# Moving SiLU steps, one read-out group and a bank drain between rounds of a scan kernel on eight cores

## The edit

Five things move; no operation is added or taken away.

- POOL's product with C in round 4 is that of group 0, where it was that of group 1. Its drained copies come in iteration 2 in place of iteration 1 of round 4, and the first part of the softplus of the next round and its second projection in iteration 3 in place of 2, in this round.
- In round 0 POOL makes the rest of the first delta (four operations of about 0.6 us) after drive 4, where it was after drive 3.
- The SiLU product of the first gate moves on POOL from round 3, group 3, to round 6, group 3.
- The bound of the second gate moves from round 6, group 3, to round 7, group 0; its three steps on ACT from round 6, groups 9 to 11, to round 7, groups 1 to 3; and its product from round 7, group 3, to group 8.
- The gating of pair 0 moves from round 7, group 0, to group 1.

```diff
-POOL_READS = ((), (), (), (0,), (1,), (0,), (), (3, 5, 7, 9))
+POOL_READS = ((), (), (), (0,), (0,), (0,), (), (3, 5, 7, 9))
@@ GpSimd, pair() @@
-                        if head and (st, g) == (0, 3):
+                        if head and (st, g) == (0, 4):
                             head_rest_of_delta()
...
-                        if not head and (st, g) == (3, 0):
+                        if not head and (st, g) == (3, 1):
                             gated(i - 1)
...
-                        if head and (st, g) == (3, 3):
+                        if last and (st, g) == (2, 3):
                             silu(SILU_OF_GATE[0], z_out[0])
-                        if last and (st, g) == (2, 3):
+                        if last and (st, g) == (3, 0):
                             bound(SILU_OF_GATE[1], z_out[1])
-                        if last and (st, g) == (3, 3):
+                        if last and (st, g) == (3, 8):
                             silu(SILU_OF_GATE[1], z_out[1])
@@ ScalarE, pair() @@
-                        if g == 1:
-                            if st == 0 and not head:
-                                drain(i - 1, True)
-                            if st == 2:
-                                drain(i, False)
+                        if (st, g) == (0, 2) and not head:
+                            drain(i - 1, True)
+                        if (st, g) == (2, 1):
+                            drain(i, False)
                         if ahead:
-                            if g == 2:
+                            if g == (3 if st == 0 and not head else 2):
                                 softplus(P1, k1, 0)
...
-                        if last and st == 2 and g >= 9:
-                            sigmoid_step(2, g - 9)
+                        if last and st == 3 and 1 <= g <= 3:
+                            sigmoid_step(2, g - 1)
@@ TensorE, pair() @@
+                        if (st, g) == (0, 2) and not head:
+                            pe.wait_ge(s["y_drained"], i * 4)
                         if read_by_pool(G - 2) and not summed_late(G - 2):
                             pe.wait_ge(s["pool_readout"], pool_reads(G - 1))
                             reduce(st, g - 2)
...
-                            if (st, g) == (0, 1) and not head:
-                                pe.wait_ge(s["y_drained"], i * 4)
...
-                        if ahead and g == 2:
+                        if ahead and g == (3 if st == 0 and not head else 2):
                             dt_proj(P1, k1, 1)
```

## What the kernel has to compute

```python
xz = x @ in_proj_w.T
xh, z = split(xz, 2)
xc = silu(depthwise_conv3x3(xh) + conv_b)           # the state
for k in range(4):                                  # four directions
    dt, B, C = split(x_proj_w[k] @ xs[k])
    delta = softplus(dt_projs_w[k] @ dt + dt_projs_b[k])
    for t in range(L):                              # 16 states per channel
        h = h * exp(delta[t] * A) + (delta[t] * xs[k][t]) * B[t]
        y[k][t] = sum_n(h * C[t]) + D * xs[k][t]
y = sum of the four y[k], turned back
y = layernorm(y) * out_norm_g + out_norm_b
y = y * silu(z)                                     # z is the gate
x = x + y @ out_proj_w.T
```

## Where the time went without the edit

| what | value |
|---|---|
| time, median of 3 runs (lowest to highest) | 810.21 us (809.98 to 811.76) |
| the profiled execution's own time; span of its slowest core, core 3 | 809.41 us; 807.7 us |
| spans of the eight cores | 801.4 to 807.7 us |
| DVE busy, 530 to 575 / 575 to 600 / 600 to 620 / 700 to 744 us | 43.84 of 45 / 24.69 of 25 / 19.73 of 20 / 43.45 of 44 us |
| POOL busy, the same stretches | 43.64 / 24.61 / 19.68 / 42.12 us |
| a drive on POOL / a bound / a SiLU product | 1.85 / 1.67 / 1.44 us |
| a scan on DVE / a product with C on DVE | 1.78 / 0.97 us |
| one SiLU step on ACT, 128x588 | 0.68 us |
| DVE waits for a drive of POOL, after 500 us | 1.9 us in 2 waits, 1.31 and 0.59, the second at 538 us |

### One profiled run, no edit

How to read it: one execution, slowest core, us unless ns; L and a number is a source line. 1 busy time by engine, 2 the same in 40 slices (tenths; PEclk the granted TensorE clock), 3 DMA queues, 4 the chain that set the end, 5 groups by cost and what they waited for, 6 DMA issues and landing times.

```text
span 807.7 us, 32722 instructions; the slowest of 8 cores (801.4 to 807.7 us)
## 1 busy us (share of the span) xinstructions
PE 675.6 (84%) x13702; PEld 557.1 (69%) x13702; DVE 547.6 (68%) x1602; ACT 439.5 (54%) x1798; POOL 390.0 (48%) x625
## 2 busy tenths in 40 slices
PE   1888888888888888888889988978888779887688
PEld 1677877877877777778777878746455456664456
DVE  6555555555555555555546655789999799999991
ACT  3555444444444444444433333587878678788772
POOL 5266531221221221211211211189999899999980
PEclk9999999999999999999989997999999999999999
DMA  8200000000000000000000000087455544754420
GB/s 253 82 4 4 3 4 4 4 4 4 4 4 4 4 4 4 4 4 4 5 2 5 4 4 4 13 212 242 161 163 160 185 111 162 192 141 163 121 70 31
DMA packets 10120, 51.49 MB, mean 64 GB/s; under 512 B 2324, under 2 KB 4468, under 8 KB 7028
## 3 DMA queue, kind: packets, MB, share of 16 engines
q1 hardware_dynamic: 9684, 49.39, 20.5%
q10 hardware_dynamic: 288, 0.01, 0.0%
HBM read 47.68 MB, written 1.71 MB: 61 GB/s over the span
## 4 chain that ended last, share of the span: by engine, by line
PE 47%; DVE 17%; ACT 12%; POOL 10%; issue 10%; DMA 3%; SPq 0%; POOLq 0%; ACTq 0%; DVEq 0%
PE ps L1470 20%; PE ps L1478 15%; DVE arena L957 9%; POOL arena L598 6%; PE ps L1497 6%; DVE h_parts L843 5%; ACT h_terms L1089 4%; ACT ps L1229 2%; ACT h_factors L1087 2%; PE ps L1513 2%; PE ps L1645 2%; DMA x_sb<-x_seq 1%; DMA wx_sb<-b_by_state 1%; POOL arena L618 1%; DVE conv_out L915 1%
## 5 line engine op out<-in xcount | busy, mean ns | idle before, releaser
L1470 PE MATMUL ps<-h_parts,wh_parts 128*128 128x24 f16 x4704 | 216.2, 185 | 57.3 <-DVE h_parts L843 57.0
L1470 PEld LDWEIGHTS ps<-h_parts,wh_parts 128*128 128x128 f16 x4704 | 161.8, 96 | 96.1 <-DVE h_parts L843 95.6
L525 POOL TENSOR_SCALAR h_terms<-h_terms 128x12 f32<-128x12 f32 x196 | 49.7, 254 | 337.0 <-DVE h_terms L845 337.0
L1478 PE MATMUL ps<-h_parts,wh_parts 128*128 128x32 f16 (+1 forms) x4704 | 193.3, 181 | 0.0
L957 DVE TENSOR_TENSOR_SCAN arena<-ps,arena 128x392 f32<-128x392 f32 (+1 forms) x133 | 172.9, 1324 | 2.8 <-POOL arena L598 1.9
L1478 PEld LDWEIGHTS ps<-h_parts,wh_parts 128*128 128x128 f16 x4704 | 160.6, 96 | 0.0
L1645 PE MATMUL ps<-arena,ident 128*128 128x196 f32 (+1 forms) x512 | 146.5, 420 | 8.5 <-POOL arena L618 6.8
L1081 ACT ACTIVATE n_factors<-ps 128x12 f32<-128x12 f32 x196 | 37.8, 193 | 210.0 <-DVE ps L804 210.0
L804 DVE TENSOR_TENSOR_SCAN ps<-rz_factors,ps 128x36 f32<-128x36 f32 (+1 forms) x392 | 85.9, 224 | 88.8 <-PE ps L1478 87.7
L1645 PEld LDWEIGHTS ps<-arena,ident 128*128 128x128 f32 x512 | 85.8, 191 | 29.8 <-issue 7.4
L978 DVE TENSOR_TENSOR arena<-arena,ps 128x784 f32<-128x784 f32 x89 | 86.4, 971 | 9.2 <-PE ps L1635 6.2
(11 more groups left out here) (250 smaller groups left out, 1058.8 us busy)
## 6 DMA issues: line engine op xcount, KB each, us to landing
wh_parts<-b_by_state SPq DMA_DIRECT2D x8, 1568.0 KB, 6.8
arena<-b_by_image SPq DMA_DIRECT2D x16, 784.0 KB, 9.4
wx_sb<-b_by_state SPq DMA_DIRECT2D x7, 1568.0 KB, 6.7
arena<-wh SPq DMA_DIRECT2D x3, 576.0 KB, 11.9
wx_sb<-wx SPq DMA_DIRECT2D x3, 576.0 KB, 13.6
x_sb<-x_seq SPq DMA_DIRECT2D x3, 392.0 KB, 7.1
z_input<-c_by_state SPq DMA_DIRECT2D x3, 392.0 KB
c_second<-c_by_state SPq DMA_DIRECT2D x3, 392.0 KB
```

Source lines behind the costliest of these rows:

```text
L1470: pe.matmul(copies(t, gate, m, LOW_COPIES)[:, :, :, S_HIGH], wh_parts[:, 1, gate, k, m * 128:(m + 1) * 128], h_parts[:, k * B:(k + 1) * B, ...
L1478: mm = pe.matmul(copies(t, gate, m, n)[:, :, :, S_LOW:S_HIGH + 1], wh_parts[:, 0, gate, k, m * 128:(m + 1) * 128], h_parts[:, k * B:(k + 1 ...
```

## On the chip

The kernel needs nearly the same time, 0.33% more.

| | before | after |
|---|---|---|
| time, median of 20 runs (lowest to highest) | 810.09 us (809.22 to 813.14) | 812.97 us (811.22 to 816.11) |
| ratio after to before, 95% interval | | 1.0033 (1.0025 to 1.0042) |
| the profiled execution's own time; span of its slowest core | 809.41 us; 807.7 us (core 3) | 812.07 us; 810.3 us (core 4) |
| DVE after 500 us waits for C spread by PE, slowest core | 6.2 us in 4 waits | 8.9 us in 6 waits |
| DVE after 500 us waits for a drive of POOL, slowest core | 1.9 us in 2 waits | 3.4 us in 4 waits |

The change makes the kernel slower by 0.33%, 2.9 us between the medians.

What follows compares the result with a forecast made beforehand. POOL was taken to set the pace up to round 3, with DVE nearly always busy after 530 us. Terms -1.44 (SiLU product), -0.4 (clock), +0.6 (drain) gave -1.2 us, slightly more if the clock stays up: 808.8 us, range 807.2 to 810.6.

Steps and rivals of the forecast that it cites:

- a clock that stays up: Whole time: slightly more gain than the summed 1.2 us if PE's granted clock does not fall; no separate size given.
- GpSimd sets the pace up to round 3: After 530 us up to round 3: POOL is as full as DVE and sets the pace; DVE stands still 4.36 us.
- a SiLU product of 1.44 us there is a loss: Round 3: without the first gate's SiLU product, POOL's product with C and everything behind it come 1.44 us earlier.
- the later rest of the softplus is worth nothing either way: At 538 us: ends a DVE wait of 0.59 us, but DVE then waits longer in round 3, so no gain.
- the drain costs 0.6 us net in round 4: Round 4: drain behind iteration 2's decays stalls DVE 1.2 us, against 0.27 and 0.33 before; 0.6 us lost.
- the clock gives 0.4 us back in round 3: Round 3: PE's idle time shrinks from 4.25 to about 3.4 us; 0.4 of the slow reduce's 1.4 us counted as gain.
- round 7 is free: Round 7: the second gate's late product falls in POOL's 2.39 us wait for PE before drive 9; no tail loss.
- The strongest way to slower: Round 7's wait not free (reads 1.4 us later), slow clock stays, drain stall 2.4 us: 812.0 us; slower by over 0.2%: 0.08.

## Looking back

### Why the prediction was wrong

The forecast was 808.8 us. Its sum was a gain of 1.2 us, which from the 810.2 us of before gives 809.0, and the rest stood for a clock that stays up. The time rose by 2.9 us instead (ratio 1.0033, interval 1.0025 to 1.0042). The main cause is two new waits, which together cost more than the shortened stall of round 3 gives. In round 4 TensorE waits 3.0 us for the drain, and its clock falls behind that: 2.4 us lost, where 0.6 was forecast. In round 0 GpSimd makes the rest of the first delta behind a wait for the DMA of B instead of inside it, and its whole chain comes later. In the mean of the cores round 3 then ended 0.6 us later than before, where the forecast had it 1.8 us earlier.

**That GpSimd sets the pace up to round 3, and that a SiLU product of 1.44 us there is a loss: held.** With only the SiLU steps moved, round 3 took 34.58 us against 35.95. With the whole change but the delta operations in their old place, the late reduce of round 3 started 105.8 us after the first scan, where it started at 107.1 before the change. In the mean of the cores of these two kernels round 3 ended 133.8 us after the first scan, against 135.5 before. That is a gain of 1.8 us, the size that the forecast had for round 3.

**That the later rest of the softplus is worth nothing either way ("no gain"): this step failed.** The rest of the softplus is the four operations that make the rest of the first delta. The prediction saw that moving them behind drive 4 ends a wait of 0.59 us of VectorE and that GpSimd is the bound, and stopped there. If GpSimd is the bound, the question is what stands in front of the operation that moves up. It is the wait for the first DMA into `wh_parts`, which groups 4 to 7 read. In the profiled execution before the change, the four operations of 0.6 us each ran while this DMA was under way, and drive 4 never waited. After it, drive 4 waited 1.20 to 3.62 us on all eight cores, and the four operations came on top. The reduce of round 3 started 1.4 us later than before, although the SiLU product was gone. With the four operations put back alone, the kernel took 810.18 us against 809.77 of before (ratio 1.0001), and round 0 took 33.85 us and not 35.73.

Not all of these 1.9 us of round 0 are the order: the DMA also landed later in the profiled execution after the change, 9.0 to 12.2 us after the first scan against 7.6 to 10.7. Over all profiled executions the order cost 0.8 us of round 0 and 1.8 us up to the end of round 3. In the whole time it cost 1.4 us: 809.94 against 808.54 us, for two kernels that both have the SiLU steps moved and round 4 as before. No row of before shows the wait, because it was hidden, but the landing of the DMA does. On core 3 it landed at 535.7 us, and drive 3 ended at 534.3, so that a drive 4 right behind it would have waited 1.4 us.

**That the drain costs 0.6 us net in round 4: the lateness was right, the clock behind it was left out, and so the size was wrong.** The sum of decays, drain, reduce and spread put the bank 1.2 us late; with TensorE kept busy by 14 unused matmuls the stall was 1.44 us, and round 4 took 33.24 us against 32.48 before, 0.8 lost. But the sum took reduce and spread at 1.4 and 0.4 us, full speed, right after 3.0 us in which TensorE has nothing to do. In the trace after the change they took up to 2.95 and 0.86 us at a granted clock of 0.50, half of the full 2.4 GHz, and the stall was 2.21 to 3.15 us on the eight cores. That is the other 1.7 us of the 2.4: round 4 took 34.90 us. The Trainium skill, page "TensorE: Matmul & The Clock Gate", section "Part 1: The HAM clock gate", says that an idle TensorE falls to 1.2 GHz and a busy one runs at 2.4. The trace agrees: where the whole reduce lay in the slow stretch it took 2.95 us, against 1.55 with the unused matmuls. The prediction had reckoned with the slow clock behind the gap of round 3, and did not ask about the gap that the change itself makes.

**That the clock gives 0.4 us back in round 3: nearly.** Before, TensorE idled 4.23 to 4.35 us there and the clock fell on all eight cores. After the change the gap was 3.5 to 3.8 us, and the reduce still took 2.11 to 2.95 us on five of them. In the mean it took 2.23 us, against 2.49 before, so 0.3 us came back.

**That round 7 is free: held.** Rounds 5 to 7 took 95.31 us before and after. The late SiLU product of the second gate fell in GpSimd's wait for TensorE ahead of drive 9, which shrank from 2.39 to 0.73 us.

The strongest way to slower that was named had the wait of round 7 not free, and a stall of 2.4 us at the drain. The first did not happen. The second did, with 2.21 to 3.15 us. So its 812.0 us came near the 812.97 measured partly by luck, as it lacks the wait of round 0.

The whole times agree with this in rough terms. Against 808.54 us with the SiLU steps moved alone, the order of the delta operations added 1.4 us, and the late drain of round 4 added 1.6 (810.18 us). Both together stand 4.1 us higher against their runs of before (2.9 above, against 1.2 below), 1.1 more than the sum of the two. The runs don't explain this rest; the spread of round 0 between executions can be behind it. The 2.4 us of round 4 are better known than the cost of the order, as round 4 took 34.90 and 34.84 us in the two kernels with the late drain and without the unused matmuls. That the SiLU moves alone make the kernel faster is likely but not shown: 808.54 us against 809.77, but a ratio of 0.9995 with an interval of 0.9981 to 1.0010.

### What to carry to other kernels

Before an operation is moved past another one on a busy engine, look at what the other one waits for, and when that arrives. The operation may be what fills that wait, and then the wait appears in no row of the trace before; here the landing time of the DMA, 1.4 us after the drive ahead had ended, told of it. When a change makes TensorE wait for something new, take the work behind the gap at half the clock, unless a gap of the same length in the same kernel shows otherwise; here the lower clock was two thirds of what round 4 lost. A copy that frees a bank belongs ahead of the decays and not behind them if another engine's next step hangs on it: the drain one iteration sooner took round 4 from 34.90 to 32.23 us.

### What the runs showed of the hardware

- In the eight cores of one execution the same gap of TensorE did not have the same effect. Behind gaps of 2.82 to 3.23 us in round 3 the four matmuls of the reduce took 1.55 or 1.56 us on five cores and 1.94 to 2.87 us on three, in the kernel with the delta operations put back. With the SiLU steps alone moved, gaps of 2.85 to 3.13 us left full speed on one core of eight.
- A gap of 1.85 us in round 4 left the clock up on core 3 with the early drain; core 6 of that kernel, with a gap of 1.94 us, took 1.89 us for the reduce and 2.58 us for the next one, and its round 4 was 0.8 us longer.
- The DMA that brings B of groups 4 to 7 to its tile lands at very different times in the cores of one execution: after the change drive 4, which starts when it lands, began 9.0 us after the first scan on core 5 and 12.3 us after it on core 2. In the seven profiled executions it landed between 7.6 and 13.0 us after the first scan.
